# The experts' second layer in five products instead of six, the last shared chunk's in two instead of three

### Which function is being tuned?

```python
E, TOPK = (8, 2); F_MOE = 176; F_SHARED = 704
probs = softmax(xf @ gate_w.T)
top_p, top_i = jax.lax.top_k(probs, TOPK)          # combine[n, e] = top_p there, else 0
h1 = jnp.einsum('nc,efc->enf', xf, expert_fc1)
h2 = jnp.einsum('nc,efc->enf', xf, expert_fc2)
h = jax.nn.silu(h1) * h2
out_e = jnp.einsum('enf,ecf->enc', h, expert_proj)  # contracts 176
y = jnp.einsum('ne,enc->nc', combine, out_e)
shared = jax.nn.silu(xf @ shared_fc1.T) * (xf @ shared_fc2.T) @ shared_proj.T   # contracts 704
y = y + jax.nn.sigmoid(xf @ shared_gate_w.T) * shared
```

### Which lines change?

The expert's 176 hidden rows are split as 112 and 64 instead of 88 and 88. The 64 rows' high part lies in partitions 0 to 63 and their low part in partitions 64 to 127 of the same buffer, and the weights are there twice, so high by high and low by high are one product over 128 rows. The two halves now lie in different numbers of partitions, so the cast and the subtraction become two instructions each. The last shared chunk's low part is written to the free partitions 0 to 63 of its high part's buffer, in the same way; its weights already were in both places.

```diff
-FX = FE // 2
+FB = P // 2
+FA = FE - FB
@@ pe_shared_project
+            if c < MC - 1:
+                products = ((uh, wh, r_), (uh, wl, r_), (ul, wh, r_))
+            else:
+                products = ((uh, wh, slice(0, P)), (uh, wl, r_))
             for t in range(GT):
-                for i, (us, ws) in enumerate(((uh, wh), (uh, wl), (ul, wh))):
+                for i, (us, ws, in_) in enumerate(products):
...
@@ pe_expert_turn
-            for h in range(2):
-                last = nc.tensor.transpose(mid[0:FX, 2 + i % 2, h * P:(h + 1) * P], ux[:, i % 2, h * FX:(h + 1) * FX],
-                                           ident32[:])
+            nc.tensor.transpose(mid[0:FA, 2 + i % 2, 0:P], ux[:, i % 2, 0:FA], ident32[:])
+            last = nc.tensor.transpose(mid[0:FB, 2 + i % 2, P:2 * P], ux[:, i % 2, FA:FE], ident32[:])
@@ pe_expert_project
-            for h in range(2):
-                for j, (us, ws) in enumerate(((uxh, wh), (uxh, wl), (uxl, wh))):
-                    last = nc.tensor.matmul(ybank[:, i % 2, 0:D], us[0:FX, i % 2, h * P:(h + 1) * P],
-                                            ws[0:FX, bass.ds(at + (O_EX + KD * 2 * FE + h * D), D)],
-                                            start=(h == 0 and j == 0), stop=(h == 1 and j == 2))
+            first, second = uxh[:, i % 2, 0:P], uxh[:, i % 2, P:2 * P]
+            products = ((first, wh, FA, 0), (first, wl, FA, 0), (uxl[:, i % 2, :], wh, FA, 0), (second, wh, P, D),
+                        (second, wl, FB, D))
+            for j, (us, ws, n, col) in enumerate(products):
+                last = nc.tensor.matmul(ybank[:, i % 2, 0:D], us[0:n, :],
+                                        ws[0:n, bass.ds(at + (O_EX + KD * 2 * FE + col), D)], start=(j == 0),
+                                        stop=(j == len(products) - 1))
@@ act_experts
-                    nc.scalar.copy(uxh[0:FX, (i - 1) % 2, :], mid[0:FX, 2 + (i - 1) % 2, 0:2 * P]).then_inc(uxh_done, 1)
+                    nc.scalar.copy(uxh[0:FA, (i - 1) % 2, 0:P], mid[0:FA, 2 + (i - 1) % 2, 0:P])
+                    nc.scalar.copy(uxh[0:FB, (i - 1) % 2, P:2 * P],
+                                   mid[0:FB, 2 + (i - 1) % 2, P:2 * P]).then_inc(uxh_done, 1)
@@ dve_shared, low
-                nc.vector.tensor_tensor(ul[r_, q % 3, :], u32[r_, q % 3, :], uh[r_, q % 3, :],
-                                        ALU.subtract).then_inc(ul_done, 1)
+                dst = ul[:, q % 3, :] if q % MC < MC - 1 else uh[0:ML, q % 3, :]
+                nc.vector.tensor_tensor(dst, u32[r_, q % 3, :], uh[r_, q % 3, :], ALU.subtract).then_inc(ul_done, 1)
@@ dve_experts
-                    nc.vector.tensor_tensor(uxl[0:FX, (i - 1) % 2, :], mid[0:FX, 2 + (i - 1) % 2, 0:2 * P],
-                                            uxh[0:FX, (i - 1) % 2, :], ALU.subtract).then_inc(uxl_done, 1)
+                    nc.vector.tensor_tensor(uxl[0:FA, (i - 1) % 2, :], mid[0:FA, 2 + (i - 1) % 2, 0:P],
+                                            uxh[0:FA, (i - 1) % 2, 0:P], ALU.subtract)
+                    nc.vector.tensor_tensor(uxh[FB:P, (i - 1) % 2, P:2 * P], mid[0:FB, 2 + (i - 1) % 2, P:2 * P],
+                                            uxh[0:FB, (i - 1) % 2, P:2 * P], ALU.subtract).then_inc(uxl_done, 1)
```

More of the change, by code:

```diff
@@ L213, in block_kernel @@
         uxh = moe_part("uxh", [P, 2, 2 * P], F16)
-        uxl = moe_part("uxl", [P, 2, 2 * P], F16)
+        uxl = moe_part("uxl", [P, 2, P], F16)
         zeros = wkv_part("zeros", [P, ZROWS // P * 2 * D], F16)
@@ L613, in pe_shared_project @@
                     pe.wait_ge(ysum_done, m)
+            if c < MC - 1:
+                products = ((uh, wh, r_), (uh, wl, r_), (ul, wh, r_))
+            else:
+                products = ((uh, wh, slice(0, P)), (uh, wl, r_))
             for t in range(GT):
-                for i, (us, ws) in enumerate(((uh, wh), (uh, wl), (ul, wh))):
+                for i, (us, ws, in_) in enumerate(products):
                     last = nc.tensor.matmul(ybank[:, t // 2, (t % 2) * D:(t % 2 + 1) * D],
-                                            us[r_, q % 3, t * P:(t + 1) * P],
-                                            ws[r_, O_SP + c * D:O_SP + (c + 1) * D],
+                                            us[in_, q % 3, t * P:(t + 1) * P],
+                                            ws[in_, O_SP + c * D:O_SP + (c + 1) * D],
                                             start=(c == 0 and i == 0 and t % 2 == 0),
-                                            stop=(c == MC - 1 and i == 2), skip_group_check=True)
+                                            stop=(c == MC - 1 and i == len(products) - 1), skip_group_check=True)
             if c == MC - 1:
@@ L2338, in packed @@
         down = i["L1_ffn_expert_proj"][e].T
-        for h in range(2):
-            at = KD * 2 * FE + h * D
-            experts[0:FX, e, at:at + D] = down[h * FX:(h + 1) * FX]
+        at = KD * 2 * FE
+        experts[0:FA, e, at:at + D] = down[0:FA]
+        experts[0:FB, e, at + D:at + 2 * D] = experts[FB:P, e, at + D:at + 2 * D] = down[FA:FE]
     w = np.zeros((P, WCOLS), np.float32)
```

### What does the profiler show before the change?

One profiled execution on the slowest core, in us unless ns is written; L12 is line 12 of the kernel. 1 busy time (PEld: TensorE's weight loads), 2 busy tenths in 40 slices (PEclk: granted clock), 3 DMA queues, 4 the chain that ended last, 5 costly groups with the idle time before them and its releaser, 6 DMA issues.

```text
span 986.4 us, 19259 instructions
## 1 busy us (share of the span) xinstructions
PE 856.7 (87%) x6378; PEld 498.9 (51%) x6378; DVE 636.3 (65%) x1486; ACT 500.8 (51%) x999; POOL 212.8 (22%) x239
## 2 busy tenths in 40 slices
PE   4989898888899989685999999999885598899995
PEld 2665665654577755353433333333334354677663
DVE  6788788776444456756767776776427596344456
ACT  4645455543355435452766666666663253455421
POOL 1101111363000066100121112112101345000173
PEclk9999999999999999698999999999996899999998
DMA  9398200121233324254001001100000112333243
GB/s 344 118 411 339 88 1 2 44 76 65 65 123 120 103 81 139 70 140 127 20 19 36 19 17 35 35 18 17 1 1 1 44 49 81 101 126 123 83 127 118
DMA packets 56301, 86.95 MB, mean 88 GB/s; under 512 B 7908, under 2 KB 44900, under 8 KB 56036
## 3 DMA queue, kind: packets, MB, share of 16 engines
q1 hardware_dynamic: 49648, 68.96, 21.1%
q0 software_dynamic: 6144, 16.79, 5.4%
q10 hardware_dynamic: 432, 0.17, 0.1%
HBM read 41.00 MB, written 45.35 MB: 88 GB/s over the span
## 4 chain that ended last, share of the span: by engine, by line
PE 57%; DVE 26%; issue 6%; ACT 6%; POOL 3%; DMA 2%; SPq 0%; DVEq 0%; ACTq 0%
PE mid L653 8%; PE ybank L1538 7%; PE mid L599 7%; DVE mxs L1465 6%; PE ybank L675 5%; PE mid L1456 5%; PE ybank L616 4%; PE low L1503 3%; PE low L643 3%; PE ybank L561 2%; DVE x L1173 2%; PE mid L545 2%; PE mid L664 2%; POOL scratch_tokens L1209 2%; PE ybank L1503 1%
## 5 line engine op out<-in xcount | busy, mean ns | idle before, releaser
L1465 DVE TENSOR_REDUCE mxs<-mid 128x1 f32<-128x256 f32 (+7 forms) x256 | 182.5, 754 | 67.2 <-PE mid L1458 67.0
L1516 ACT ACTIVATE shared<-low 128x512 f32<-128x512 f32 (+2 forms) x192 | 91.4, 505 | 62.5 <-PE low L1503 62.3
L616 PE MATMUL ybank<-wh,shared 128*128 128x256 f16 (+1 forms) x384 | 74.9, 283 | 17.7 <-DVE shared L1138 12.1
L1184 DVE SCALAR_TENSOR_TENSOR shared<-mid,shared 128x176 f32<-128x176 f32 x78 | 26.7, 342 | 93.7 <-ACT shared L852 93.7
L653 PE MATMUL mid<-wh,shared 128*128 x312 | 85.5, 321 | 0.0
L835 ACT ACTIVATE shared<-mid 128x512 f32<-128x512 f32 (+1 forms) x48 | 28.5, 596 | 103.3 <-PE mid L599 103.2
L1217 POOL DMA_INDIRECT shared<-scratch_outputs,shared x32 | 31.4, 980 | 211.3 <-DMA scratch_outputs<-hT 202.3
L1209 POOL DMA_INDIRECT scratch_tokens<-stage,shared x64 | 64.8, 1012 | 52.5 <-DVE shared L976 34.6
L848 ACT COPY shared<-low 128x512 f16<-128x512 f16 x78 | 45.7, 586 | 58.0 <-PE low L643 57.8
L1147 DVE SCALAR_TENSOR_TENSOR shared<-mid,shared 128x512 f32<-128x512 f32 (+1 forms) x48 | 33.2, 691 | 59.4 <-PE mid L599 43.9
L599 PE MATMUL mid<-xTh,wh 128*128 128x512 f16 x176 | 68.4, 389 | 1.6 <-DVE shared L1147 1.6
(11 more groups left out here) (305 smaller groups left out, 2013.5 us busy)
## 6 DMA issues: line engine op xcount, KB each, us to landing
scratch_tokens<-shared SPq DMA_DIRECT2D x34, 512.0 KB, 7.3
stage<-in_w SPq DMA_DIRECT2D x20, 535.5 KB, 6.8
hT<-scratch_tokens SPq DMA_DIRECT2D x78, 128.0 KB, 2.0
scratch_outputs<-hT SPq DMA_DIRECT2D x78, 128.0 KB, 2.0
scratch_operands<-hT SPq DMA_DIRECT2D x48, 128.0 KB, 1.8
shared<-scratch_operands SPq DMA_DIRECT2D x16, 208.0 KB
x<-in_x SPq DMA_DIRECT2D x4, 512.0 KB, 9.3
out_x<-x SPq DMA_DIRECT2D x4, 512.0 KB, 3.1
```

The source lines that it names most:

```text
L616: last = nc.tensor.matmul(ybank[:, t // 2, (t % 2) * D:(t % 2 + 1) * D], us[r_, q % 3, t * P:(t + 1) * P], ws[r_, O_SP + c * D:O_SP + (c + ...
L1465: nc.vector.tensor_reduce(mxs[:, v:v + 1], flat[:, 0:(qt + 1) * P], AX.X, ALU.max).then_inc(mx_done, 1)
L1516: nc.scalar.activation(prob_t[s % 3][:, j, c0:512], s_bank[e % 3][:, c0:512], ACT.Exp, scale=1 / SS).then_inc(exp_done, 1)
```

### How long did it take before?

| | |
|---|---|
| median of 3 runs | 986.55 us (985.2 to 989.64) |
| the profiled execution's own time | 988.12 us |
| its span | 986.4 us |
| TensorE matmul busy | 856.7 us (87%), 6378 instructions |
| VectorE busy | 636.3 us (65%) |
| ScalarE busy | 500.8 us (51%) |
| GpSimd busy | 212.8 us (22%) |
| chain that ended last, TensorE's share | 57% |
| chain that ended last, VectorE's share | 26% |

### What was predicted before the run?

The prediction took TensorE to bound the expert loops: 8.6 us saved there plus 2.4 us in the last shared chunk, with added casts and subtractions hidden, made 11 us and 975.5 us, range 970.5 to 981.0.

### What happened to the run time?

The edit hardly moved the run time (+0.27%).

| | before | after |
|---|---|---|
| median (20 runs each) | 988.16 us | 990.53 us |
| range | 984.57 to 990.08 | 987.58 to 993.78 |
| ratio, 95% interval | | 1.0027 (1.0016 to 1.0038) |
| span of the profiled execution | 986.4 us | 986.0 us |
| TensorE busy, matmuls | 856.7 us, 6378 | 854.0 us, 6268 |

The changed kernel is slower by about 2.4 us, clear of the noise but small. The 110 products are gone (78 + 32), and the time with them is not: TensorE's busy time fell by 2.7 us only. The two profiled executions have nearly equal spans, so the 2.4 us cannot be read from them; what can be read is where the expected 11 us did not appear. From the start of its first transposes to the start of its last product, the first expert loop ran from 256.9 to 342.7 us before and from 255.4 to 341.4 after, the second from 843.1 to 929.3 and from 841.5 to 927.9: 172 us for the two in both kernels.

A forecast was written before the change was run, and what follows sets the result against it.

The forecast's parts named there:

- TensorE is the bound: Expert loops: TensorE busy 41.81 of 42 us, so each of 78 removed products saves 0.11 us, 8.6 us in all.
- The number of rows contracted changes nothing in this pace that I can see: Expert projection products: starts stay 0.11 us apart whatever the rows contracted, since the columns stay 256.
- The last shared chunk: Shared projection: four products fewer in each of 8 groups, 3.5 us at most, counted as 2.4 us after waits.
- The second cast and subtraction: Expert tiles, ScalarE and VectorE: additions stay hidden, low half ready by 305.7 us, its projection starting at about 305.9.
- The strongest way to the slower side: Expert turns: late cast and subtraction make TensorE wait some 0.15 us in each of 78, ending near 990 us.

### Why was the prediction wrong?

The prediction was 975.5 us, 11 us faster than before; measured was 990.53 against 988.16 us, 0.27% slower (0.16 to 0.38%). The prediction took 0.11 us, the distance between two starts, for each of 78 products removed from the experts (8.6 us), and 2.4 us for the last shared chunk. The main cause of the outcome is that a removed product shortened nothing in the experts: one turn of their loop, the work on one tile, stayed at 2.13 us, and the two loops took 172 us before and after. Two things kept it there, and each alone would have been enough.

**"TensorE is the bound" was the step that failed.** The busy share (41.81 of 42 us) was read as the array's, and as if the turn were the sum of its products. But the step from the last product of a turn to the next transposes was longer than its product needs, with 0.20 to 0.24 us of idle time of the weight loads put down to issue in each turn, and it was not asked what filled it. It was TensorE's sequencer, which issues its instructions: once a turn it loads the tile's expert into a register (0.30 us) and computes addresses (0.15 us and more), every 2.13 us in both kernels, and the transposes' weights come right behind. With the last product widened to 128 rows the array had one product less per turn and no slow step, and the turn was still 2.14 us, the 0.11 us reappearing as idle time ahead of the transposes, and the loops took 172 us. With the look-up left out, the unchanged kernel fell by 1.5% to 971.64 us, its turn to 2.00 us and its loops to 159 us; the changed one with 128 rows went to 960.31 us, 11.3 us below that. The saving of 11 us was about right for an array that sets the pace, though in part by luck: the loops gave 7 us of it and the shared chunk at most 4.4, where 8.6 and 2.4 had been counted. This array was held by the issue of its instructions.

**"The number of rows contracted changes nothing in this pace that I can see" was the second step that failed, at 64 rows.** A 64-row product behind one over more rows, or the other way round, starts 0.21 us after its neighbour instead of 0.11. The trace of before already showed it at the start of the last shared chunk (a step of 0.21 us from 252.55, into its first 64-row product). The Trainium skill, page TensorEngine Tiling (Array Packing), section Key Properties, says that changing the tiling mode, not just the tile, drains TensorE, and its list of modes has 64 rows as one of them; the traces agree, with 0.10 us for each change, and 72 rows showed none. That list (section Available Configurations) has 128 rows by 64 columns as a mode too, and there the traces show no price: the changed loop's transpose with 64 columns of weights starts 0.11 us from both its neighbours (302.21, 302.32, 302.43 us). So a drain is the likely reason for the 0.10 us, and no run here shows it as such. In the experts the extra 0.10 us into the 64-row product eats the 0.11 us saved, while the step out falls into the time that TensorE waited for the look-up anyway. Without the look-up the step out shows too, with a turn of 2.10 us: the change as made took 983.81 us, with 128 rows 960.31 us, and the kernel before 971.64 us.

**The last shared chunk**, with the last 64 hidden rows of the shared expert, was to bring 2.4 us and cost some instead. Its 128-row and 64-row products alternate, so eight products with steps of 0.21 us took 1.59 us where twelve with steps of 0.11 took 1.42 us; over its 8 occurrences 8 x 0.17 = 1.4 us slower. With the same eight in another order, 128 rows first, the chunk took 0.98 us and the kernel, with nothing else changed, 985.3 us (ratio 0.9978, 0.9959 to 0.9997). These 1.4 us are the only part of the 2.4 us slowdown that rows show. The chunk's part alone gave a ratio of 1.0011 (0.9997 to 1.0025), which does not settle it; where the remaining microsecond lies stays open, and the interval of the slowdown itself is 1.6 to 3.8 us.

**The second cast and subtraction** stayed hidden, as said: 0.27 + 0.26 and 0.29 + 0.28 us, and the low half was ready about 0.9 us ahead of its product; with both in it, the loop without the look-up ran at 1.89 us a turn. The strongest way to the slower side had been named as their coming late, ending near 990 us. That figure was met by luck: the slowdown came another way.

### What carries over to other kernels?

A TensorE that is busy without a gap may still be paced by its sequencer: list the distances between starts over one turn, and treat one that is longer than its product needs as a second limit, just under the first. In a loop with a look-up of addresses, price the register load and the arithmetic before pricing a product. When products with 64 rows stand among larger ones, count the changes between them, put like with like, or widen the small ones if the added rows are harmless: here that turned a loss of 0.27% into a gain of 0.33%, and the rows place it in the shared chunk, since the experts' turn stayed at 2.14 us.

### What did the runs show of the hardware?

- A step into or out of a 64-row product took 0.21 us, between products of 88, 112 or 128 rows 0.11 us, and from 128 to 72 rows 0.11 us, with 256 columns (the step out also into transposes of 128 columns) at a granted clock of 1.00. Cutting 24 rows from one product of six made the kernel 0.41% slower (0.27 to 0.55%).
- One register load with its address arithmetic, per turn of 2.13 us, cost the unchanged kernel 1.5% of its time (1.2 to 1.8%), though no list of busy time shows it. With it the turns of the loop vary, most from 2.07 to 2.25 us; without it nearly all are 2.00. Which part of it costs most, the load, the arithmetic per product or the check of the range, was not tried.
